# Cross and self-attention joined into one program with hand-laid SBUF; first loads and weight splits of cross-attention reordered

### Which function is being tuned?

```python
x = x + xattn(_layernorm(x), ctx_1024, ctx_1024, ...)   # 16 heads of 64, biases, softmax, Wo, LayerNorm with gamma, beta
x = x + attn(_layernorm(x), ...)                        # 16 heads of 16, rotary embedding
x = x + ffn(_layernorm(x), ...)                         # shared expert + top 2 of 8 routed experts

# inside xattn
q = (query @ Wq + bq).reshape(b, sq, N_HEAD, KEY_DIM)
k = (key @ Wk + bk).reshape(b, key.shape[1], N_HEAD, KEY_DIM)
v = (value @ Wv + bv).reshape(b, value.shape[1], N_HEAD, VALUE_DIM)
scores = jnp.einsum('bqhd,bkhd->bhqk', q, k) / TEMP
attn = jax.nn.softmax(scores, axis=-1)
out = jnp.einsum('bhqk,bkhd->bqhd', attn, v).reshape(b, sq, N_HEAD * VALUE_DIM)
out = out @ Wo + bo + residual
```

### Which lines change?

Cross-attention and self-attention become one block, each engine running first the one list and then the other. SBUF is laid out by hand: what cross-attention is done with first (split Wq and Wk, raw context, `q_st`) shares its place with self-attention's tensors; both share the PSUM banks and one identity. Self-attention's weight loads are issued in cross-attention's last group, and its setup and four early steps (pairs -2 and -1) are put between the steps of the final turn, in which cross-attention finishes its last tiles. The loads of the expert weights keep their order and come one pair later.

At the start, x, then the halves of Wk and Wq that group 0 needs first are loaded; Wk's second half (heads 8 to 15) is transposed and split in the first two steps of group 0, and so is Wq's second half split there; Wk is now transposed per head by 64-column matmuls that write both partition halves, so that each split takes 128 partitions where it took 64. `wqb` is computed on GpSimd by a tree of additions instead of on VectorE. Only context 0 is transposed before the first fold. The scores of a half wait for the folds pair by pair rather than for the last four at once.

The core of the diff (changes of indentation left out; old lines are shown at the new indentation):

```diff
-        out += [("ctxT", b) for b in range(GB)]
         out.append(("xT",))
         out += [("q", 1, m) for m in range(2)]
+        out.append(("ctxT", 0))
         out += [("fold", 1, h) for h in range(HALF)]
-        out.append(("qbk",))
+        out += [("ctxT", b) for b in range(1, GB)]
         return out
     for s in range(STEPS):
         half, b = divmod(s, GB)
+        if kind == 0 and s == 0:
+            out.append(("qbk0",))
+        if kind == 0 and s < 2:
+            out += [("wk", 2 * s), ("wk", 2 * s + 1)]
...
+    def between(name, eng, s):
+        if s == 0:
+            following.start[name](eng)
+        for k in {1: (0, 1), 2: (2,), 4: (3,)}.get(s, ()):
+            following.step[name](eng, k)
+    def weights_spent(eng, g):
+        wait_filled(eng, g, ("fold", 0, HALF - 1), GROUPS - 1 - g.at)
+        eng.wait_ge(ctx_split, GB * GROUPS)
...
-        sp.dma_start(wstage[:, 0:2048].rearrange("p (c n) -> p c n", c=DC),
-                     t["L0_xattn_Wk"].rearrange("(c p) n -> p c n", p=P)).then_inc(weights_in, 16)
-        sp.dma_start(wstage[:, 2048:4096].rearrange("p (c n) -> p c n", c=DC),
-                     t["L0_xattn_Wq"].rearrange("(c p) n -> p c n", p=P)).then_inc(weights_in, 16)
...
+        sp.dma_start(x_in[:, :, :], x_ap(x_tiles, 0)).then_inc(x_loaded, 16)
+        load_w("L0_xattn_Wk", wk_raw, 0, wk_in)
+        load_w("L0_xattn_Wq", wq_raw, 0, wq_in)
+        sp.dma_start(bq[:, :], t["L0_xattn_bq"].rearrange("(m p) -> p m", p=P),
+                     allow_slow_non_contiguous=True).then_inc(bq_in, 16)
+        sp.dma_start(bq_low[:, :], t["L0_xattn_bq"].rearrange("(h d) -> d h", d=DK),
+                     allow_slow_non_contiguous=True).then_inc(bq_in, 16)
+        sp.dma_start(biases[:, 0], t["L0_xattn_bk"].partition_broadcast(P)).then_inc(bk_in, 16)
+        load_w("L0_xattn_Wq", wq_raw, 1, wq_in)
...
+                load_ctx(g, 0)
+                sp.dma_start(biases[:, 1], t["L0_xattn_bq"].partition_broadcast(P)).then_inc(bq_wide_in, 16)
+                for b in range(1, GB):
                     load_ctx(g, b)
+                load_w("L0_xattn_Wk", wk_raw, 1, wk_in)
...
+            if g.kind == GROUPS - 1:
+                weights_spent(sp, g)
+                sp.wait_ge(x1_stored, 16 * 3)
+                following.load(sp)
+                for k in range(2):
+                    following.step["sp"](sp, k)
...
+        def weights_by_bk(c):
+            src = wq_raw[:, c, :] if c < DC else biases[:, 1]
+            nc.gpsimd.tensor_tensor(products[:, 0], src, biases[:, 0], ALU.mult).then_inc(wqb_step, 1)
+            pool.wait_ge(wqb_step, WQB_STEPS * c + 1 + (c == DC))
+            n = DK // 2
+            parts = products[:, 0].rearrange("p (h d) -> p h d", d=DK)
+            for i in range(WQB_STEPS - 1):
+                out = parts[:, :, 0:n] if n > 1 else wqb[:, c, :].unsqueeze(2)
+                nc.gpsimd.tensor_tensor(out, parts[:, :, 0:n], parts[:, :, n:2 * n], ALU.add).then_inc(wqb_step, 1)
+                pool.wait_ge(wqb_step, WQB_STEPS * c + i + 2 + (c == DC))
+                n //= 2
...
+            if g.kind == GROUPS:
+                weights_spent(pool, g)
+                following.start["pool"](pool)
+                for k in range(3):
+                    following.step["pool"](pool, k)
...
-                for b in range(GB):
-                    ctx_upper(g, b)
                 xT_upper(g)
+                act.wait_ge(bq_in, 32)
                 for m in range(2):
                     q_upper(g, 1, m)
+                for j in range(2, 4):
+                    first_wk_upper(j)
+                ctx_upper(g, 0)
...
+                if g.kind == GROUPS:
+                    between("act", act, s)
...
+                wq_lower(0)
                 xT_lower(g)
-                dve.wait_ge(biases_in, 32)
-                weights_by_bk(range(DC))
-                split_wqb()
+                for j in range(2):
+                    first_wk_lower(j)
+                dve.wait_ge(bq_in, 32)
                 for m in range(2):
                     q_lower(g, 1, m)
+                for j in range(2, 4):
+                    first_wk_lower(j)
+                ctx_lower(g, 0)
                 for h in range(HALF):
                     fold_lower(g, 1, h)
-                weights_by_bk([DC])
-                nc.vector.tensor_scalar(wqb[:, DC, :], wqb[:, DC, :], SCALE, None, ALU.mult).then_inc(wqb_step, 1)
-                dve.wait_ge(wqb_step, 2 * DC + 4)
-                keep_qbk(g)
+                for b in range(1, GB):
+                    ctx_lower(g, b)
                 total = chain[1]
                 continue
...
             for s in range(STEPS):
                 half, b = divmod(s, GB)
-                if s == 0 and g.cur:
+                if s == 0 and g.kind == 0:
+                    dve.wait_ge(wqb_done, 2)
+                    keep_qbk(g, ("qbk0",))
+                    wait_freed(dve, g, ("qbk0",))
...
+                if g.kind == 0 and s < 2:
+                    for i in range(2 * s, 2 * s + 2):
+                        wk_lower(g, i)
+                if g.kind == 0 and s == 1:
+                    wq_lower(1)
...
-                for h in range(HALF - RING, HALF):
-                    if half == 0:
-                        wait_freed(pe, g, ("fold", 1, h), -1)
-                    else:
-                        wait_freed(pe, g, ("fold", 0, h))
...
+                if b == 0:
+                    for h in (2 * p, 2 * p + 1):
+                        if half == 0:
+                            wait_freed(pe, g, ("fold", 1, h), -1)
+                        else:
+                            wait_freed(pe, g, ("fold", 0, h))
...
-                for b in range(GB):
-                    do_ctxT(g, b)
                 do_xT(g)
+                pe.wait_ge(wq_lo_done, 1)
                 do_q(g, 1)
+                for j in range(2, 4):
+                    wk_heads(scores[:, j // 2, j % 2, :], 2 * j).then_inc(setup_T, 1)
+                do_ctxT(g, 0)
+                pe.wait_ge(setup_lo, 4)
                 do_fold(g, 1, range(HALF))
-                pe.wait_ge(wqb_done, 1)
-                do_qbk(g)
+                for b in range(1, GB):
+                    do_ctxT(g, b)
...
+                if g.kind == 0 and s == 0:
+                    pe.wait_ge(wqb_done, 1)
+                    do_qbk(g, ("qbk0",))
+                if g.kind == 0 and s < 2:
+                    for i in range(2 * s, 2 * s + 2):
+                        do_wkT(g, i)
+                if g.kind == 0 and s == 2:
+                    pe.wait_ge(wq_lo_done, 2)
+                if g.kind == 0 and s == 3:
+                    for i in range(4):
+                        wait_freed(pe, g, ("wk", i))
...
+                if g.kind == GROUPS:
+                    if s == 0:
+                        pe.wait_ge(exp_done, PAIRS * STEPS * GROUPS)
+                    if s == 4:
+                        ring_idle(pe)
+                    between("pe", pe, s)
...
-    for k in range(-2, STEADY):
+    for k in range(0, STEADY):
...
-            if load_ahead and g.kind in (-1, 0, NT // 2 - 2):
-                load_ahead(sp, (-1, 0, NT // 2 - 2).index(g.kind))
+    def sync(sp):
+        for g in pair_turns(sp):
+            for s in range(2):
+                sp_step(sp, g, s)
+            if g.kind in (0, 1, NT // 2 - 2):
+                load_ahead(sp, (0, 1, NT // 2 - 2).index(g.kind))
...
+    first = [Pair(-2, -2), Pair(-1, -1)]
+    def early_step(of):
+        return lambda eng, k: of(eng, first[k // 2], k % 2)
...
-    cross_attention(nc, t, x1)
...
+        with ExitStack() as both:
+            banks = [both.enter_context(nc.psum_tensor(f"banks{i}", [P, 4, 512], F32)) for i in range(2)]
+            attend, opening = self_attention(nc, both, t, x1, x2, xl, xT, logits, ident, Region(nc, early, EARLY_ROOM),
+                                             banks[0], banks[1], load_ahead)
+            cross = cross_attention(nc, both, t, x1, ident, Region(nc, early, EARLY_ROOM), Region(nc, late, room),
+                                    banks[0], banks[1], opening)
         with nc.Block() as block:
+                @block.sync
+                def _(sp):
+                    cross.sync(sp)
+                    attend.sync(sp)
```

More of the change, by code:

```diff
@@ L43, with __init__, take @@
 LINKS_PER_GROUP = 47
-def placed(nc, ctx, name, shape, dt):
-    at = -(-nc.sbuf_base // 32) * 32
-    return ctx.enter_context(nc.sbuf_tensor(name, shape, dt)), at
+WQB_STEPS = 7
+Opening = namedtuple("Opening", "load start step")
+Stage = namedtuple("Stage", "sync gpsimd scalar vector tensor")
+class Region:
+    def __init__(self, nc, start, size):
+        self.nc, self.at, self.end = nc, start, start + size
+    def take(self, name, shape, dt=F32):
+        at, size = self.at, -(-4 * int(np.prod(shape[1:])) // 32) * 32
+        assert at + size <= self.end, (name, at, size, self.end)
+        self.at += size
```

(327 more changed lines are left out.)

1932 lines of the change are left out of this document (932 added, 1000 removed).

### Where does the old version spend its time?

The page is one execution under the profiler, slowest core; times in us unless marked ns, Lnnn a source line. Parts: engine busy times, 40 slices in busy tenths (PEclk is TensorE's granted clock), DMA queues, the critical chain, the costliest instruction groups (busy, mean ns, idle before and its releaser), DMA issues. The chain is left out here.

```text
span 2418.2 us, 48915 instructions
## 1 busy us (share of the span) xinstructions
PE 2153.8 (89%) x16724; PEld 1870.7 (77%) x16725; DVE 1592.4 (66%) x3520; ACT 1286.3 (53%) x3078; POOL 680.5 (28%) x657
## 2 busy tenths in 40 slices
PE   4899999999999999999999996689887737999997
PEld 4788888888888888888888885477766636888886
DVE  6667767767767767767767763588875415666665
ACT  4655556556556556556556552366663214555554
POOL 1001001001011011001001000477761640667775
PEclk8999999999999999999999998799998858999999
DMA  4001001001000001001001001522242201233332
GB/s 137 7 21 31 5 25 30 13 18 30 13 17 30 13 17 30 13 17 30 13 17 30 9 1 42 195 77 76 80 142 86 71 27 52 49 55 54 54 53 44
DMA packets 102671, 104.39 MB, mean 43 GB/s; under 512 B 14033, under 2 KB 92625, under 8 KB 102609
## 3 DMA queue, kind: packets, MB, share of 16 engines
q1 hardware_dynamic: 86736, 84.62, 11.3%
q0 software_dynamic: 15872, 18.95, 5.0%
HBM read 72.73 MB, written 30.81 MB: 43 GB/s over the span
## 5 line engine op out<-in xcount | busy, mean ns | idle before, releaser
L441 ACT ACTIVATE probs<-scores,nbias 128x256 f32<-128x256 f32 x512 | 235.5, 474 | 181.1 <-DVE nbias L579 179.3
L771 PE MATMUL scores<-ctxT_hi,qk_hi 128*128 128x256 f32 x1024 | 300.0, 293 | 11.9 <-DVE qk_lo L521 10.7
L771 PE MATMUL scores<-ctxT_hi,qk_lo 128*128 128x256 f32 x1024 | 289.7, 283 | 0.0
L771 PE MATMUL scores<-ctxT_lo,qk_hi 128*128 128x256 f32 x1024 | 288.4, 282 | 0.0
L521 DVE TENSOR_TENSOR pT_lo<-ring,pT_hi 128x512 fp32r<-128x512 f32 x256 | 166.4, 686 | 164.1 <-ACT pT_hi L408 163.1
L368 POOL TENSOR_TENSOR rstd<-mv,power 128x2 f32<-128x2 f32 x32 | 22.2, 695 | 724.6 <-DVE mv L621 724.6
L408 ACT ACTIVATE qk_hi<-ring 128x512 fp32r<-128x512 f32 x256 | 139.5, 612 | 154.4 <-PE ring L815 151.6
L771 PE MATMUL ring<-pT_hi,ctx_hi 128*128 128x512 f32 x512 | 206.9, 404 | 10.4 <-DVE ctxT_lo L521 6.0
L521 DVE TENSOR_TENSOR qk_lo<-ring,qk_hi 128x512 fp32r<-128x512 f32 x256 | 159.0, 683 | 78.2 <-ACT qk_hi L408 78.1
L771 PEld LDWEIGHTS scores<-ctxT_hi,qk_hi 128*128 128x128 f32 x1024 | 193.9, 189 | 15.6 <-issue 14.0
L771 PE MATMUL ring<-pT_hi,ctx_lo 128*128 128x512 f32 x512 | 201.8, 394 | 0.0
(11 more groups left out here) (259 smaller groups left out, 5966.8 us busy)
## 6 DMA issues: line engine op xcount, KB each, us to landing
ctx_raw<-in_ctx_dram SPq DMA_DIRECT2D x64, 256.0 KB, 2.8
experts_w<-in_L_ffn_We_dram SPq DMA_DIRECT2D x24, 512.0 KB, 8.5
x_in<-in_x_dram SPq DMA_DIRECT2D x16, 256.0 KB, 2.8
x_again<-in_x_dram SPq DMA_DIRECT2D x16, 256.0 KB, 2.8
x_stream<-z SPq DMA_DIRECT2D x16, 256.0 KB, 2.2
s_x<-x_stream SPq DMA_DIRECT2D x32, 128.0 KB, 2.1
s_x_again<-x_stream SPq DMA_DIRECT2D x32, 128.0 KB, 2.1
x_normalised<-s_xl SPq DMA_DIRECT2D x32, 128.0 KB, 1.7
```

The lines of the kernel that those rows point to most:

```text
L441: nc.scalar.activation(probs[:, s % 2, p, :], scores[:, s % 2, p // 2, (p % 2) * SK:(p % 2 + 1) * SK], ACT.Exp, bias=nbias[:, s % 2, p:p + ...
L771: last = nc.tensor.matmul(out, a, b, start=(n == 0), stop=(n == 3 * len(pairs) - 1))
```

### How fast was the old version?

| what | value |
|---|---|
| time, median of 3 | 2417.84 us (2415.29 to 2418.09) |
| profiled execution, time / span | 2419.91 us / 2418.2 us |
| PE busy (matmul) | 2153.8 us, 89% |
| VectorE / ScalarE / GpSimd busy | 66% / 53% / 28% |

### What happened to the run time?

Slower: a run takes 1.2% more time than it did.

The changed kernel takes 2446.29 us (median; 2445.2 to 2448.88), where the kernel before took 2417.91 us in the same runs: ratio 1.0119, 95% interval 1.0106 to 1.0132. It is slower by 28 us. The profiled execution's span is 2445.0 us.

What follows compares the result with a forecast made beforehand. TensorE, over nine tenths busy in cross-attention's loop, was taken to leave gains mainly at two joints: opening 16, middle joint 22, loop waits 5, together 43 us off 2417.84, about 2375 us, range 2358 to 2396.

Steps and rivals of the forecast that it cites:

- the first sentence: Cross-attention's loop: little can change between the joints, as TensorE is over nine tenths busy there; only 5 us gained.
- the sum: Whole kernel: 16 us at the start, 22 between the attentions, 5 in the loop, 43 us off 2417.84.
- Opening: Start of cross-attention: first scores near 30 us instead of 51.22, 21 us saved, 5 returned in group 0, net 16.
- the second halves: Group 0 of cross-attention: four banks of transposes and splits come back there, costing an estimated 5 us.
- Middle joint: Cross-attention's last store to self-attention's first scores, 35.5 us: 22 saved, 13 kept, as in-order lists wait for each other.
- Waits for folds by pairs: Cross-attention's loop: TensorE waits 10.7 us in total for `qk_lo` ahead of the scores; waiting by pairs returns about 5.
- The way to a slower end that I named: GpSimd tree stalls group 0 by 16 us, early steps' waits lengthen the tail over 35.5; about 2425 us, slower chance 0.03.

### Why was the prediction wrong?

The changed kernel took 2446 us where 2375 were forecast, with a chance of 0.03 for slower. The main cause is the place of VectorE's code. Cross-attention's loop is 264 VectorE instructions, the same in both programs, but the new opening has a shorter list, so that the loop begins 17 instructions earlier (after 192 instead of 209). There VectorE stands 4.6 us at every jump back, and in the one turn read closely only instruction packets move meanwhile; a turn takes 95.7 us instead of 89.9, 75 us over 13 turns. Twelve bare semaphore increments ahead of VectorE's list, and nothing else, brought the turn to 89.4 us and the time to 2370.53 us, ratio 0.9794 (0.9777 to 0.981) to the kernel before. Moving the list by 256 left the loss where it was, and moving the list of the kernel before to the same place, by 239, put the loss into it (96.0 us a turn). The Trainium skill, "Runtime: NRT & Kernel Launch", section "Instruction fetch mechanics", has the mechanism: blocks of 256 instructions, two held, and a taken branch to another waits. The traces agree in that a shift by 256 changes nothing and one by 12 does, though smaller blocks that divide 256 would fit these shifts as well. Not settled is what is brought: five packets of 8.2 KB a turn are 41 KB, not a whole number of that page's blocks of 16 KiB.

The step that failed is the first sentence: "Between the joints little can change: cross-attention's loop keeps TensorE over nine tenths busy". The loop's instructions are nearly unchanged, and I took its time as unchanged too: the sum has nothing for the loop but 5 us gained. Measured, its 13 turns took 75.2 us longer than before (1244.0 for 1168.8), and 81.8 us longer than the same loop 12 instructions further on (1162.2). VectorE has idle time in a turn, but the jump back comes where the next peak, softmax, and the transposed probabilities hang on it: TensorE waits 45.4 us in ten turns for `pT_lo`, a wait that the run with twelve increments does not have, and the 4 us after one such wait show a granted clock of 0.65, between the levels of 1.2 and 2.4 GHz; the next 4 us show 1.00 again. So a turn loses more than VectorE's idle 4.6 us. Against the run with twelve increments it loses 6.3 us (95.7 for 89.4), which by TensorE's busy time from 400 to 1300 us are 4.8 us more of standing idle and 1.5 us more for the same work, at a mean clock of 0.98 instead of 1.00; against the kernel before it is 5.8, as the waits by pairs give some 0.5 back.

The terms of the sum, each against its measurement:

- Opening, 16 us forecast: x and half of the weights are loaded first, which was to bring the first query matmul at about 11 us and the first scores near 30. They came at 12.23 and 29.24 us, the scores 22.0 earlier than before. The loop's first store came 14.1 us earlier, so the second halves, put at 5 us, and what else lies between took back 7.9. Right, 2 us too large.
- Middle joint, 22 us forecast: of the 35.5 us between cross-attention's last store and self-attention's first scores, 13 were to stay. From SyncE's register move for the loop's last store to self-attention's first scores the kernel gained 34.9 us. I had taken the in-order lists to make the two programs wait for each other; the way from that move to cross-attention's last store grew by only 5.9 us (181.3 to 187.2), and self-attention's first scores no longer follow that store but start 5.3 us ahead of it. Right in kind, too small by 13 us.
- Waits for folds by pairs, 5 us forecast. With twelve increments ahead of VectorE's list, 13 turns take 1162.2 us with these waits and 1168.5 with the old ones: 6.3 us in the loop. Right.
- Not in the sum: self-attention's scores take 5.3 us longer (269.8 for 264.5). The first loads of the expert weights are now issued inside this stretch (from 1578.38 us), where they began just ahead of it before (1532.60 us); whether they are the cause was not tried.

With the loop back in a good place the medians differ by 48 us (2418.64 to 2370.53); the sum was 43. That these are so near is in part luck, as errors of the terms offset each other: by that run's profile the opening gave 13.1 us, the joint 34.9 and the loop 6.6, and self-attention's scores and the rest, which the sum did not have, took 5.5 and 2.8 back. The way to a slower end that I named, a late GpSimd tree for `wqb` and a longer tail, did not happen: the tree ended at about 32.9 us, and TensorE's product of its result was with VectorE at 33.71, after 2.61 us of idle time. The waits of the early steps cost the tail 5.9 us against 35 gained.

### What carries over to other kernels?

When an edit adds or removes instructions ahead of a loop, the loop's own time is open until the trace shows it: look for idle time for "issue" once a turn, ahead of its first instruction, and for instruction packets in a steady stretch that had none. Here a loop of 264 VectorE instructions lost 6.3 us a turn at one place and nothing of it 12 instructions further on; loops of other lengths were not run. A few bare instructions ahead of the loop settle the question in one run. A change that gains at every place it aims at can still lose at one that it does not touch.

### What did the runs show of the hardware?

- A jump back that has to bring its code cost VectorE 4.5 to 4.6 us on average (4.8 at most) in three kernels, with five packets of 8.2 KB a turn in the changed kernel; a loop of 264 VectorE instructions paid it when it began after 192 or 448 instructions of the program's list and not after 204 or 209.
- 256 bare semaphore increments at the head of VectorE's list held its first work row back from 3.60 to 25.38 us, some 0.09 us each, and put the loop's first store 20.5 us later; 239 in the kernel before, where VectorE's first split otherwise starts at 10.85 us, put it 10.5 us later.
- A short idle stretch of TensorE cost twice: 4.58 us of waiting, and then a granted clock of 0.65 in the 4 us behind it; after three more such waits (4.51 to 4.62 us) it was 0.54 to 0.59.
